# Distance attention on eight cores: the inverses of the row sums moved from ScalarE to VectorE

### What does this kernel compute?

```python
def _L0_attn_ref(X, W_in, b_in, W_out, b_out):     # EPS = 1e-4, P_POW = 2
    ...
    Q, K, V, G = jnp.split(P, splits, axis=-1)
    W = jnp.power(EPS + _cdist(Q, K), -P_POW)
    W = W / (EPS + jnp.sum(W, axis=-1, keepdims=True))
    A = jnp.einsum('hbts,hbse->hbte', W, V)
    H = G * A
    ...
    return H @ W_out + b_out
x = x + _L0_attn_ref(_layernorm(x), ...)
x = x + einsum('bsi,oi->bso', _layernorm(x), sign(weight))
```

### What does the change do?

ScalarE's activation per accumulator goes. VectorE instead turns the 64 x 512 row sums in 32 x 32 squares into `sE`, so that column 0 of each square holds 32 different sums; it adds EPS to these 16 columns and takes their reciprocal (`rinv`, 64 x 16); in a later block it turns `rinv`, each column read 32 times, back into `sE`, and one block on it multiplies the accumulator by `sE` once instead of twice. The product with the gate stays in its block. `rinv` lies where `mv` and `rs` of the layer norms lie.

```diff
-        def normalise(n, step):
+        def sums_turned(n):
+            a0 = 64 * ((n // 4) % 2)
+            r0 = 64 - a0
+            vector.wait_ge(s_av, 16 * n + 16)
+            if n >= 1:
+                vector.wait_ge(s_n, 5 * n)
+            vector.transpose(out=sE[a0:a0 + 64, :], in_=pA[n % 2][r0:r0 + 64, :]).then_inc(s_n, 1)
+            vector.wait_ge(s_n, 5 * n + 1)
+            vector.tensor_scalar(out=rinv[a0:a0 + 64, :],
+                                 in0=sE[a0:a0 + 64, :].rearrange("p (j c) -> p j c", c=32)[:, :, 0],
+                                 scalar1=EPS, scalar2=None, op0=ALU.add).then_inc(s_n, 1)
+            vector.wait_ge(s_n, 5 * n + 2)
+            vector.reciprocal(out=rinv[a0:a0 + 64, :], in_=rinv[a0:a0 + 64, :]).then_inc(s_n, 1)
+
+        def inverse_spread(n):
+            a0 = 64 * ((n // 4) % 2)
+            vector.wait_ge(s_n, 5 * n + 3)
+            vector.transpose(out=sE[a0:a0 + 64, :].rearrange("p (j c) -> p j c", c=32),
+                             in_=rinv[a0:a0 + 64, :].unsqueeze(2).to_broadcast([64, 16, 32])).then_inc(s_n, 1)
+
+        def scale_sums(n):
+            a0 = 64 * ((n // 4) % 2)
+            acc = pA[n % 2][a0:a0 + 64, :]
+            vector.wait_ge(s_n, 5 * n + 4)
+            vector.tensor_tensor(out=acc, in0=acc, in1=sE[a0:a0 + 64, :], op=ALU.mult).then_inc(s_n, 1)
+
+        def gate(n):
             h, qc = n // 4, n % 4
             a0 = 64 * (h % 2)
             acc = pA[n % 2][a0:a0 + 64, :]
-            if step == 0:
-                vector.wait_ge(s_se, n + 1)
-                vector.tensor_tensor(out=acc, in0=acc, in1=sE[a0:a0 + 64, :], op=ALU.mult).then_inc(s_n, 1)
-            elif step == 1:
-                vector.wait_ge(s_n, 2 * n + 1)
-                vector.tensor_tensor(out=acc, in0=acc, in1=sE[a0:a0 + 64, :], op=ALU.mult).then_inc(s_n, 1)
-            else:
-                gated = Hp[h // 2][a0:a0 + 64, qc * 512:(qc + 1) * 512]
-                vector.wait_ge(s_n, 2 * n + 2)
...
             k = b - 9 - LAGB
-            if k >= 0 and k % 8 in (0, 2, 4) and k // 8 < NACC:
-                normalise(k // 8, (k % 8) // 2)
+            n = k // 8
+            if k >= 0 and n < NACC:
+                if k % 8 == 0:
+                    sums_turned(n)
+                elif k % 8 == 2:
+                    inverse_spread(n)
+                elif k % 8 == 3:
+                    scale_sums(n)
+                elif k % 8 == 4:
+                    gate(n)
...
-        def row_inverse(n):
...
-            scalar.activation(out=sE[a0:a0 + 64, :], in_=pA[n % 2][r0:r0 + 64, :], func=AF.Abs_reciprocal_sqrt,
-                              bias=EPS).then_inc(s_se, 1)
...
-            k = b - 7 - LAGB
-            if k >= 0 and k % 8 == 0 and k // 8 < NACC:
-                row_inverse(k // 8)
```

More of the change, by code:

```diff
@@ L119, in build_nc @@
     rs = [at(f"rs{i}", [128, 1], F32, o_lns + 64 + 32 * i) for i in range(2)]
+    rinv = at("rinv", [128, 16], F32, o_lns)
     woutb = at("woutb", [128, NCH * D], BF16, o_xnt)
@@ L173, in build_nc @@
     s_av = sem("av")
-    s_se = sem("rowinv")
     s_n = sem("normalised")
@@ L616, in normalise @@
             acc = pA[n % 2][a0:a0 + 64, :]
-            if step == 0:
-                vector.wait_ge(s_se, n + 1)
-                vector.tensor_tensor(out=acc, in0=acc, in1=sE[a0:a0 + 64, :], op=ALU.mult).then_inc(s_n, 1)
-            elif step == 1:
-                vector.wait_ge(s_n, 2 * n + 1)
-                vector.tensor_tensor(out=acc, in0=acc, in1=sE[a0:a0 + 64, :], op=ALU.mult).then_inc(s_n, 1)
-            else:
-                gated = Hp[h // 2][a0:a0 + 64, qc * 512:(qc + 1) * 512]
-                vector.wait_ge(s_n, 2 * n + 2)
-                vector.wait_ge(s_e0, GPP) if h < 2 else vector.wait_ge(s_ppf, GPP * (h // 2))
-                vector.tensor_tensor(out=gated, in0=acc, in1=gated, op=ALU.mult).then_inc(s_h, 1)
+            gated = Hp[h // 2][a0:a0 + 64, qc * 512:(qc + 1) * 512]
+            vector.wait_ge(s_n, 5 * n + 5)
+            vector.wait_ge(s_e0, GPP) if h < 2 else vector.wait_ge(s_ppf, GPP * (h // 2))
+            vector.tensor_tensor(out=gated, in0=acc, in1=gated, op=ALU.mult).then_inc(s_h, 1)
         def add_early(g):
```

### What does the profiler show before the change?

One profiled execution on the slowest core, in us unless ns is written; L12 is line 12 of the kernel. 1 busy time (PEld: TensorE's weight loads), 2 busy tenths in 40 slices (PEclk: granted clock), 3 DMA queues, 4 the chain that ended last, 5 costly groups with the idle time before them and its releaser, 6 DMA issues.

```text
span 2197.2 us, 27492 instructions; the slowest of 8 cores (2185.9 to 2197.2 us)
## 1 busy us (share of the span) xinstructions
PE 1734.9 (79%) x7336; PEld 615.6 (28%) x7336; DVE 1640.8 (75%) x1718; ACT 2010.6 (92%) x1758; POOL 1965.7 (89%) x612
## 2 busy tenths in 40 slices
PE   5878888788877877788877877788878878777778
PEld 2322222222222222222222222222222222222234
DVE  6657787777777787777777787777777687777685
ACT  4589999999999999999999999999999999999821
POOL 4369999999999999999999999999999999999950
PEclk9979999999999999999999999999999899999999
DMA  8400101010010101010000001010100006100121
GB/s 242 122 13 1 25 1 25 0 25 1 6 20 1 25 1 25 1 25 1 16 10 11 15 1 25 1 25 1 25 1 12 4 1 186 50 1 1 49 87 77
DMA packets 16450, 63.57 MB, mean 29 GB/s; under 512 B 3120, under 2 KB 3504, under 8 KB 15152
## 3 DMA queue, kind: packets, MB, share of 16 engines
q1 hardware_dynamic: 13088, 49.75, 7.6%
q0 software_dynamic: 3216, 12.06, 3.2%
HBM read 50.93 MB, written 8.39 MB: 27 GB/s over the span
## 4 chain that ended last, share of the span: by engine, by line
ACT 42%; PE 28%; issue 14%; DVE 13%; POOL 1%; DMA 1%; ACTq 1%; DVEq 0%; SPq 0%; POOLq 0%
ACT yr L736 24%; ACT yr L747 15%; DVE yr L592 12%; PE pS L355 10%; PE pp L294 5%; PE pA L448 5%; PE pp L304 3%; PE pp L517 2%; ACT sE L762 1%; PE pS L492 1%; DMA xst<-x 1%; POOL wr L833 1%; PE pA L304 1%; PE pS L315 1%; ACTq L731 0%
## 5 line engine op out<-in xcount | busy, mean ns | idle before, releaser
L833 POOL TENSOR_TENSOR wr<-yr 128x2048 bf16<-128x2048 f32 x512 | 1838.5, 3599 | 86.3 <-ACT yr L747 76.8
L592 DVE SCALAR_TENSOR_TENSOR yr<-yr,pS 128x1024 f32<-128x1024 f32 x1024 | 1206.3, 1218 | 476.1 <-ACT yr L736 474.8
L736 ACT ACTIVATE yr<-pS 128x1024 f32<-128x1024 f32 x1024 | 1016.2, 1065 | 36.2 <-PE pS L355 33.7
L747 ACT ACTIVATE yr<-yr 128x2048 f32<-128x2048 f32 x512 | 1003.1, 1959 | 0.0
L355 PE MATMUL pS<-Qh,Kh 68*128 68x512 bf16 x2048 | 623.5, 386 | 401.8 <-DVE yr L592 393.0
L448 PE MATMUL pA<-wr,Vs 128*128 128x512 bf16 x2048 | 708.7, 387 | 2.8 <-POOL wr L833 2.8
L355 PEld LDWEIGHTS pS<-Qh,Kh 68*128 68x128 bf16 x2048 | 141.3, 97 | 810.7 <-issue 801.8
L448 PEld LDWEIGHTS pA<-wr,Vs 128*128 128x128 bf16 x2048 | 191.0, 97 | 323.9 <-issue 127.2
L294 PE MATMUL pp<-XnT,Wkq 128*128 128x512 bf16 x768 | 229.4, 388 | 3.2 <-ACT XnT L720 3.2
L294 PE MATMUL pp<-XnT,Wvg 128*128 128x512 bf16 x768 | 222.9, 379 | 0.9 <-ACT Vs L705 0.9
L294 PEld LDWEIGHTS pp<-XnT,Wkq 128*128 128x128 bf16 x768 | 75.4, 99 | 97.4 <-issue 14.1
(11 more groups left out here) (63 smaller groups left out, 793.1 us busy)
## 6 DMA issues: line engine op xcount, KB each, us to landing
xst<-x SPq DMA_DIRECT2D x32, 512.0 KB, 5.8
xt<-x SPq DMA_DIRECT2D x16, 512.0 KB, 7.5
y<-xt SPq DMA_DIRECT2D x16, 512.0 KB, 2.6
Kh<-st SPq DMA_DIRECT2D x14, 512.0 KB
Wkq<-w_kq POOLq DMA_DIRECT2D x8, 512.0 KB, 5.2
Wvg<-w_vg POOLq DMA_DIRECT2D x8, 512.0 KB, 5.1
wffn<-w_ffn SPq DMA_DIRECT2D x1, 4096.0 KB, 34.1
Qh<-st SPq DMA_DIRECT2D x14, 256.0 KB
```

Of the source, the lines that this page charges most:

```text
L592: vector.scalar_tensor_tensor(out=yr[:, o:o + 1024], in0=yr[:, o:o + 1024], scalar=0.5 / EPS, in1=pS[u % 2][:], op0=ALU.add, op1=ALU.mult) ...
L736: scalar.activation(out=yr[:, o:o + 1024], in_=pS[u % 2][:], func=AF.Abs_reciprocal_sqrt).then_inc(s_p1, 1)
L747: scalar.activation(out=yr[:, o:o + 2048], in_=yr[:, o:o + 2048], func=AF.Abs_reciprocal_sqrt, bias=EPS * EPS, scale=2.0 * EPS).then_inc(s ...
L833: gpsimd.tensor_tensor(out=wr[b % YB][:], in0=yr[:, o:o + 2048], in1=yr[:, o:o + 2048], op=ALU.mult).then_inc(s_sq, 1)
```

### What were the times without the change?

| | |
|---|---|
| time, median of 3 | 2198.3 us (2197.94 to 2200.68) |
| the profiled execution: time, span of the slowest core | 2198.7 us, 2197.2 us |
| granted TensorE clock of the cores | 0.971 to 0.981 |
| ScalarE (ACT) busy | 2010.6 us, 92% |
| GpSimd (POOL) busy | 1965.7 us, 89% |
| TensorE (PE) busy | 1734.9 us, 79% |
| VectorE (DVE) busy | 1640.8 us, 75% |
| chain that ended last | ACT 42%, PE 28%, issue 14%, DVE 13% |

### What happened to the run time?

New time over old: 1.1214, so slower.

The changed kernel takes 2465.28 us (2464.69 to 2473.72) against 2199.49 us of the kernel before on the same chip: a ratio of 1.1214, with a 95% interval of 1.1191 to 1.1238; the ratio leaves out one execution of the kernel before, of 2224.06 us, that fell into a slower state of the chip. The changed kernel is 266 us slower; the forecast was 2167 us.

The account below looks back on a forecast made before the run. The prediction took ScalarE to set the pace in the loop of 512 blocks, with GpSimd the near second. From 2198.3 us it took 39 us off ScalarE and added back 8, giving 2167 us, range 2154 to 2190.

Parts of the forecast that it names:

- two operations on 16 columns, some 0.15 us each: On VectorE, per accumulator: the add of EPS and the reciprocal, estimated at some 0.15 us each.
- That fits mostly into the idle time.: VectorE's extra work, about 1.0 us per accumulator over three blocks, mostly fits its idle time; the next block's slack helps.
- each near the product of the same shape: On VectorE: two turnings of 64x512, not measured beforehand, each put near the product's 0.68 us.
- way to the slower side: Turnings cost twice a product or more, delaying second pass and scores 0.7 us per accumulator; GpSimd paces: 2205 us; slower 0.06.
- The change takes about 39 us off ScalarE.: On ScalarE: 64 activations of 592 ns go, 37.9 us, about 39 us with the gap after each.
- I take off about 8 us: Part of ScalarE's saving expected lost, about 8 us, to GpSimd's little room to catch up and crowded VectorE blocks.
- near second: GpSimd nearly sets the pace: its square takes 3.599 us a block, with 86.3 us idle in all.
- The sum of 2167 us: Whole kernel: 2198.3 - 39 + 8 = 2167 us; chance of faster by over 0.2% was 0.87.

### Why was the prediction wrong?

**The step that failed: "two operations on 16 columns, some 0.15 us each".** The forecast priced the add of EPS and the reciprocal by their size alone. The main cause of the loss is in this term, and in one of the two operations. The add, a tensor_scalar on 64x16 elements with both operands in SBUF, took 3747 ns in the mean, 239.8 us in all instead of about 10. It could not run beside GpSimd, which is busy with its squares almost without a break: all 64 adds ended 25 to 38 ns after the end of a GpSimd instruction. With the sums turned within PSUM, so that the add reads them from there, and all else kept, it took 172 ns and the kernel 2152.78 us instead of 2465.28. With GpSimd's squares cut in halves it took 1251 ns in the mean. That is shown; that the thing held is an access path of SBUF which both engines use is the reading that fits these runs. For an add that does not wait, the price was near: 172 ns, and 247 for the reciprocal.

The Trainium skill states that reading: its page "SBUF — State Buffer", section "Who interferes with whom", says that VectorE and GpSimd share one pair of SBUF ports, that `tensor_scalar` can enter a mode that takes it, and that whoever issues first holds the pair for its whole instruction while the other is blocked. This case's trace agrees in the add that waits for the end of a square, and in GpSimd's square, which stays at 3599 ns. The Trainium skill's same section states that a VectorE instruction with at most one SBUF input, outside these modes, does not contend. The reciprocal, at 244 to 250 ns in all 64 cases, behaved like such an instruction. The trace differs from the section in one point: in 11 of the 64 adds the wait did not end with the first instruction of GpSimd but went on for 7 to 9 us.

**"That fits mostly into the idle time."** The forecast let VectorE's slack take up 1.0 us more per accumulator. At that price it would have: with the add's source in PSUM the kernel got faster than before. The add spent 229 us more on VectorE than with its source in PSUM (239.8 against 11.0), but between these two kernels the span fell by 313 us (2463.2 to 2150.5). The rest, some 84 us, fits the stall's tail: late second passes free `pS` late, TensorE stands idle, and its clock then drops to the lower level (0.50 in the 6 us behind one such wait, where the two products of a unit's scores took 1.06 us against 0.59 ahead of it; 0.900 over the span of the changed kernel, 0.975 with the source in PSUM). How much of the 84 us is the clock, no run separates.

**The turnings of 64x512, "each near the product of the same shape".** Right: 714 and 702 ns against 697. The forecast's way to the slower side, turnings of twice that cost, did not happen; the loss came by an instruction that the forecast had priced at almost nothing.

**"The change takes about 39 us off ScalarE."** Right in kind and near in size, as the kernel with the add's source in PSUM shows: ScalarE's busy time there is 1966.2 us against 2010.6 in the kernel before, 44 us less, and the span 2150.5 against 2197.2.

**"I take off about 8 us" for GpSimd as near second and for crowded VectorE blocks.** Not needed. With the wait gone, GpSimd's idle time ahead of its squares went from 86.3 to 38.3 us and ScalarE's ahead of its first passes from 36.2 to 31.4. The sum of 2167 us was 14 us too high for a kernel without the wait (2152.78 us), and had no term for the wait itself.

Why the wait was so long each time is a matter of place. With the add alone put into the kernel before, right behind the second passes, its median was 378 ns and the kernel took 2258.22 us; with the changed kernel's add moved to such a place the median was 484 ns and the time 2263.86 us. Both are still slower than before, and a few waits of 7.7 to 10.5 us hold most of the adds' time there. What decides which adds lose several turns stays open. The changed kernel's trace shows that turns were lost only where GpSimd went on without a gap (23 of 23), that 19 adds got their turn there all the same, and that none was lost where GpSimd left a gap of 23 ns or more. Each of the eleven long waits ended only when GpSimd had nothing left to do, and it had nothing because its next square depends on the second passes that stood behind the add.

### What carries over to other kernels?

Before moving a small VectorE operation into a stretch where GpSimd works without a break, ask for each of its operands whether it lies in SBUF: a tensor_scalar of 16 columns cost 3.7 us there and 0.17 us with its source in PSUM, and the reciprocal beside it nothing extra. The price of an instruction is not only its size: look at what the other engines are running at the place where it will stand. In a trace, a short operation whose duration varies (177 to 9035 ns here) and whose end coincides with another engine's end is waiting, although the profile counts it as busy.

### What did the runs show of the hardware that was not expected?

- VectorE's add from SBUF to SBUF waits for GpSimd, its reciprocal and its turning from SBUF to SBUF do not (3465 against 248 and 702 ns in the mean, in the kernel with the reciprocal ahead of the add).
- The wait can outlast several GpSimd instructions: up to 9.0 us in the changed kernel and 10.5 us with the add at another place, at squares of 3.6 us. In the changed kernel turns were lost only at ends where GpSimd's next instruction began 31 to 54 ns before the end, never where it began 23 ns or more behind it. The profile shows no idle time for it; it stands in the add's own duration.
- GpSimd loses nothing by it: its square takes 3599 or 3600 ns in the kernel before, in the changed kernel and with the add's source in PSUM.
